# One chunk in 32 of the message gather fetched row by row by SyncE and ScalarE

## What was changed

The last chunk of slot 3 in each turn is no longer fetched by GpSimd. Its 128 rows are fetched by 128 DMAs of one row each, 64 issued by SyncE and 64 by ScalarE, into two buffers that alternate by turn. The source row comes from a register; eight registers are loaded from SBUF at a time. A part is 16 rows of an engine, and four parts make its share of a turn. In the loop each engine issues one part after each group's loads or relu. Ahead of the loop SyncE issues seven parts (112 rows) after the first four groups' loads; ScalarE issues four parts ahead of its first relu and three after its fourth. VectorE adds slot 3 in two instructions, of seven chunks and of one.

```diff
+HAND = P // 2
+HK = 8
+        def gathers(s):
+            return K - 1 if s == RING - 1 else K
+        class Hand:
+            def __init__(self, eng, who, name):
+                self.eng, self.who = eng, who
+                self.r = [eng.alloc_register(f"{name}_row{i}") for i in range(HK)]
+            def rows(self, j, part):
+                eng = self.eng
+                eng.wait_ge(hand_ids, 16)
+                if part == 0 and not (isinstance(j, int) and j == 0):
+                    eng.wait_ge(hand_in[self.who], j * (16 * HAND))
+                if part == 0 and not (isinstance(j, int) and j <= 1):
+                    eng.wait_ge(m_sum, j * RING - 2)
+                eng.sem_inc(passed, 1)
+                for at in range(part * HAND // 4, (part + 1) * HAND // 4, HK):
+                    eng.load(self.r, hand_i[self.who:self.who + 1, bass.ds(j, 1), at:at + HK]
+                             .rearrange("o j r -> o (j r)"))
+                    for i, r in enumerate(self.r):
+                        p = self.who * HAND + at + i
+                        eng.dma_start(hand[p:p + 1, bass.ds(j % 2, 1), :].rearrange("o j f -> o (j f)"),
+                                      table[bass.ds(eng.snap(r, min_val=0, max_val=NPAD - 1), 1), :]) \
+                            .then_inc(hand_in[self.who], 16)
 # SyncE
-                    sp.wait_ge(gathered[s], j * 16 * K)
+                    sp.wait_ge(gathered[s], j * (16 * gathers(s)))
+            by_hand = Hand(sp, 0, "sp")
+            sp.wait_ge(split, LAST.ended(LEAD))
+            sp.dma_start(hand_i, src_h).then_inc(hand_ids, 16)
             for s in range(RING):
                 group_loads(0, s, False)
             for s in (x1_out, tab_out, own_out):
                 sp.wait_ge(s, 16 * (NBK + 1))
             sp.dma_start(own[:, :], own_dram).then_inc(own_in, 16)
+            for part in range(4):
+                by_hand.rows(0, part)
+            for part in range(3):
+                by_hand.rows(1, part)
             with sp.Fori(1, SUPER) as j:
                 for s in range(RING):
                     group_loads(j, s, True)
+                    if s == 0:
+                        by_hand.rows(j, 3)
+                    else:
+                        by_hand.rows(j + 1, s - 1)
             sp.wait_ge(final_out, 16 * NB)
+            for s in hand_in:
+                sp.wait_ge(s, SUPER * 16 * HAND + 12 * HAND)
 # GpSimd
-                    for k in range(K):
+                    for k in range(gathers(s)):
 # ScalarE
+            by_hand = Hand(act, 1, "act")
+            act.wait_ge(tab_out, 16 * (NBK + 1))
             w.load(0)
+            for part in range(4):
+                by_hand.rows(0, part)
             for m in range(RING):
                 relu_group(m, m)
+            for part in range(3):
+                by_hand.rows(1, part)
             with act.Fori(1, SUPER) as j:
                 w.load(j)
                 for s in range(RING):
                     message_group(j * RING + s, s)
+                    if s == 0:
+                        by_hand.rows(j, 3)
+                    else:
+                        by_hand.rows(j + 1, s - 1)
 # VectorE
-            def add_rows(m, s):
+            def add_rows(m, s, m_super):
                 dve.wait_ge(m_done, m + 3)
-                dve.wait_ge(gathered[s], (m - s) * 32 + 16 * K)
+                n = gathers(s)
+                dve.wait_ge(gathered[s], (m - s) * (4 * n) + 16 * n)
                 r = rows_g[:, s, :, :].rearrange("p k f -> p (k f)")
-                dve.tensor_tensor(r, ps_m[s % 2][:, :], r, ALU.add).then_inc(m_sum, 1)
+                if n == K:
+                    dve.tensor_tensor(r, ps_m[s % 2][:, :], r, ALU.add).then_inc(m_sum, 1)
+                else:
+                    dve.tensor_tensor(r[:, 0:n * P], ps_m[s % 2][:, 0:n * P], r[:, 0:n * P], ALU.add)
+                    for h in hand_in:
+                        dve.wait_ge(h, (m - s) * (4 * HAND) + 16 * HAND)
+                    j = m_super
+                    dve.tensor_tensor(r[:, n * P:GE], ps_m[s % 2][:, n * P:GE],
+                                      hand[:, bass.ds(j % 2, 1), :].rearrange("p i f -> p (i f)"), ALU.add) \
+                        .then_inc(m_sum, 1)
```

More of the change, by code:

```diff
@@ L63, with gnn_kernel @@
 COLS = ["g0", "g1", "b0", "b1", "u_b1", "m_b2"]
-def gnn_kernel(nc, x, src_c, dst_c, dst_g, dst_r, edge_t, consts, codes, bases, pair_bases, mats, rows, cols, out):
+def gnn_kernel(nc, x, src_c, src_h, dst_c, dst_g, dst_r, edge_t, consts, codes, bases, pair_bases, mats, rows, cols, out):
     ctx = ExitStack()
@@ L125, in gnn_kernel @@
         urelu_b = small[:, 0:BW]
+        cut_s = BW + (SUPER + 1) * HAND
+        hand_i = small[0:2, BW:cut_s].bitcast(I32).rearrange("e (j r) -> e j r", r=HAND)
+        hand = small[:, cut_s:cut_s + 2 * D].rearrange("p (i f) -> p i f", i=2)
         flat = rows_g[:, :, :, :].rearrange("p r k f -> p (r k f)")
@@ L254, in gnn_kernel @@
         passed = sem("passed")
+        hand_ids, hand_in = sem("hand_ids"), [sem("hand_in0"), sem("hand_in1")]
         e_hot, e_summed, e_added = sem("e_hot"), sem("e_summed"), sem("e_added")
@@ L579, in group_loads @@
                 sp.dma_start(dtb[s % 2], dst_g[bass.ds(g, 1), :].partition_broadcast(P)).then_inc(dt_in[s % 2], 16)
+            by_hand = Hand(sp, 0, "sp")
+            sp.wait_ge(split, LAST.ended(LEAD))
+            sp.sem_inc(passed, 1)
+            sp.dma_start(hand_i, src_h).then_inc(hand_ids, 16)
             for s in range(RING):
@@ L1728, in update_step, with message_group @@
                     dve.tensor_tensor(blk(agg, b), ps_u[step][:, 0:BW], blk(cnt, b), ALU.add).then_inc(u_sb, 1)
-            def message_group(m, s, earlier=True, update=True):
+            def message_group(m, s, earlier=True, update=True, of=0):
                 hot_t_visits(m, s)
@@ L1738, in message_group @@
                     hot_visits(w.of(s - 1), m - 1)
-                add_rows(m, s)
+                add_rows(m, s, of)
             link(dve.tensor_copy(ps_iota, con[:, C_IOTA:C_IOTA + P]))
@@ L1752, in _ @@
                 for s in range(RING):
-                    message_group(j * RING + s, s)
+                    message_group(j * RING + s, s, of=j)
             hot_visits(w.of(RING - 1), NG - 1)
@@ L1794 @@
         "src_c": by_chunk(flat_src),
+        "src_h": np.ascontiguousarray(padded(flat_src.reshape(SUPER, RING * GE)[:, -P:], SUPER + 1)
+                                      .reshape(SUPER + 1, 2, HAND).transpose(1, 0, 2)),
         "dst_c": by_chunk(flat_dst),
```

## What the kernel has to compute

```
# after the GNN block: x1 [6250, 128]
m   = relu(x1[src] @ W_src + x1[dst] @ W_dst + edge_attr @ W_edge + b1)   # [106250, 128]
agg = segment_mean(m, dst, 6250)                 # then @ msg_w2 + msg_b2
u   = relu([x1, agg] @ upd_w1 + upd_b1) @ upd_w2 + upd_b2
out = x1 + u
```

## Baseline

| what | before |
| --- | --- |
| time, median of 3 (lowest to highest) | 2765.26 us (2764.11 to 2768.93) |
| profiled execution, its own time | 2763.45 us |
| its span and mean granted TensorE clock | 2761.7 us, 0.933 |
| PE busy | 2292.0 us (83%) |
| DVE busy | 1393.9 us (50%) |
| POOL busy | 1685.6 us (61%) |
| ACT busy | 646.4 us (23%) |
| 1800 to 2600 us: PE, DVE, POOL, ACT busy in each 200 us | 159 to 166, 91 to 94, 152, 21 to 23 us |

### One profiled run, no edit

The page is one execution under the profiler, slowest core; times in us unless marked ns, Lnnn a source line. Parts: engine busy times, 40 slices in busy tenths (PEclk is TensorE's granted clock), DMA queues, the critical chain, the costliest instruction groups (busy, mean ns, idle before and its releaser), DMA issues.

```text
span 2761.7 us, 71891 instructions
## 1 busy us (share of the span) xinstructions
PE 2292.0 (83%) x21578; PEld 1984.7 (72%) x21579; DVE 1393.9 (50%) x4711; ACT 646.4 (23%) x1306; POOL 1685.6 (61%) x1810
## 2 busy tenths in 40 slices
PE   2489988899887999997999996888887787878786
PEld 2346766677676888886888885777777777777775
DVE  8577877787752333332333333444454444444443
ACT  1156666676530001010111111111111111111110
POOL 2024444544436777756677766777777777777774
PEclk8699999999998999998999998998999998999998
DMA  4234344434455667665777666555555554555552
GB/s 128 82 111 157 124 138 154 151 117 157 153 173 196 223 239 242 237 204 189 245 245 235 230 226 210 160 158 157 163 172 153 160 169 143 171 158 172 152 162 83
DMA packets 253825, 476.52 MB, mean 173 GB/s; under 512 B 126846, under 2 KB 191756, under 8 KB 247147
## 3 DMA queue, kind: packets, MB, share of 16 engines
q1 hardware_dynamic: 172506, 325.70, 34.2%
q0 software_dynamic: 68400, 142.83, 18.8%
q10 hardware_dynamic: 12768, 6.42, 0.8%
HBM read 384.85 MB, written 89.95 MB: 172 GB/s over the span
## 4 chain that ended last, share of the span: by engine, by line
PE 29%; issue 17%; POOL 17%; DMA 16%; DVE 13%; DVEq 4%; ACT 1%; SPq 1%; ACTq 0%; POOLq 0%
PE ps_h L684 14%; POOL rows_g L659 12%; DMA own<-parts_dram,idxg 8%; POOL own L615 5%; DMA rows_g<-table,idx 4%; DMA idx<-src_c 3%; DVE own L1437 2%; PE ps_t L684 2%; DVE own L1449 2%; PE ps_b L988 2%; PE ps_x L988 2%; PE ps_x L684 2%; PE ps_h L960 1%; DVEq L411 1%; PE ps_b L684 1%
## 5 line engine op out<-in xcount | busy, mean ns | idle before, releaser
L615 POOL DMA_INDIRECT own<-parts_dram,idxg x816 | 784.8, 962 | 554.2 <-PE ps_h L684 304.1
L659 POOL DMA_INDIRECT rows_g<-table,idx x832 | 805.1, 968 | 263.5 <-issue 245.1
L684 PE MATMUL ps_h<-ring,tab 128*128 128x256 bf16 (+2 forms) x7497 | 928.9, 274 | 4.3 <-issue 2.2
L684 PEld LDWEIGHTS ps_h<-ring,tab 128*128 128x128 bf16 (+1 forms) x7497 | 719.6, 100 | 135.4 <-issue 17.3
L960 PE MATMUL ps_h<-onehot,tab 128*128 x2432 | 324.7, 295 | 74.8 <-issue 56.1
L960 PEld LDWEIGHTS ps_h<-onehot,tab 128*128 128x128 f32 x2432 | 306.5, 207 | 81.2 <-issue 80.1
L1211 ACT ACTIVATE tab<-rows_g 128x1024 f32<-128x1024 f32 x104 | 109.9, 1057 | 951.1 <-DVE rows_g L1709 937.2
L684 PE MATMUL ps_h<-onehot,own 128*128 128x128 bf16 x2448 | 191.3, 221 | 75.3 <-DMA own<-parts_dram,idxg 66.8
L1449 DVE TENSOR_SCALAR own<-iota,rows_g 128x392 bf16<-128x392 f16 x792 | 213.7, 324 | 62.1 <-issue 34.8
L684 PEld LDWEIGHTS ps_h<-onehot,own 128*128 128x128 bf16 x2448 | 162.4, 98 | 85.6 <-issue 48.8
L1684 DVE SCALAR_TENSOR_TENSOR onehot<-ps_t,con,dst_f 128x1024 f32 x152 | 194.2, 1278 | 8.4 <-issue 7.7
(11 more groups left out here) (203 smaller groups left out, 2666.0 us busy)
## 6 DMA issues: line engine op xcount, KB each, us to landing
ring<-adj_dram SPq DMA_DIRECT2D x32, 3136.0 KB
tab<-edge_t SPq DMA_DIRECT2D x104, 512.0 KB
tab<-dst_g SPq DMA_DIRECT2D x104, 512.0 KB
adj_dram<-ring SPq DMA_DIRECT2D x16, 3136.0 KB, 11.1
rows_g<-table,idx POOLq DMA_INDIRECT x832
own<-parts_dram,idxg POOLq DMA_INDIRECT x816
small<-xt_dram SPq DMA_DIRECT2D x48, 192.0 KB
parts_dram<-tab SPq DMA_DIRECT2D x96, 96.0 KB
```

The costliest lines, as they stand in the source:

```text
L615: pool.indirect_dma_start(rows3[:, s.slot(i), :], None, parts_dram[s.layer % 2], bass.IndirectOffsetOnAxis(ap=idxg[:, s.odd, i:i + 1], axi ...
L659: pool.indirect_dma_start(rows_g[:, s, k, :], None, table, bass.IndirectOffsetOnAxis(ap=idx[:, s, k:k + 1], axis=0),).then_inc(gathered[s] ...
L684: return nc.tensor.matmul(at, lhs, rhs, start=start, stop=stop, skip_group_check=True)
```

## Expected

GpSimd bounds the message stage before, SyncE after: 1759 us, plus 100 groups at 10.8 us, less the last part (9 us), plus about 49 us after the last load, is 2879 us; predicted 2880 us, range 2768 to 3040 us.

## Measured

The kernel now needs 22.6% more time.

| what | before | after |
| --- | --- | --- |
| time, median of 4 | 2765.37 us | 3393.52 us (3387.66 to 3396.27) |
| ratio | 1 | 1.2263, 95% interval 1.2245 to 1.2282 |
| profiled execution, its own time | 2763.45 us | 3393.57 us |
| its span and granted TensorE clock | 2761.7 us, 0.933 | 3391.8 us, 0.863 |
| POOL busy | 1685.6 us | 1663.3 us |

A forecast was written before the change was run, and what follows sets the result against it.

The forecast's parts named there:

- Direction and mechanism: Message stage: GpSimd bounds before; SyncE's row issues become the bound, ScalarE just under; chance of slower 0.84.
- What is taken away, 33 us: GpSimd in the message stage: 26 gathers fewer at 1.27 us, all on the path, leaving 9.85 us a group.
- The stall at the start: Ahead of SyncE's loop: 112 rows delay group 4's indices 63 us to about 1759 us; GpSimd stalls about 45 us.
- SyncE's issue time in the loop: SyncE's loop: 0.56 us a row, address work and register loads included, so 9.0 us for 16 rows a group.
- the forecast of 10.8: SyncE's loop, us a group: 9.0 us of row issues plus 1.8 us for its own three issues.
- The range: Whole kernel: 2768 to 3040 us; 0.50 us a row gives about 2773 us, 0.65 us about 3030 us.

## Afterwards

### Why the prediction was wrong in size though right in kind

- **Direction and mechanism: right.** The prediction said that GpSimd bounds the message stage, that SyncE becomes the bound through the time it takes to issue rows, and that ScalarE comes just under it. After the change SyncE has no wait left from 2000 to 3200 us, where it waited 567 us of 800 before, and GpSimd fell from 709 gathers in 900 us to 418. With SyncE's rows alone the kernel took 3388 us and with ScalarE's alone 3358 us, beside 3394 us with both.
- **What is taken away, 33 us: right.** With the 26 gathers gone and no row fetched in their place, the time was 2736 us, 34 us (28 to 39) under the 2770 us of the kernel before in the same comparison.
- **The stall at the start, group 4's indices at about 1759 us and 45 us of GpSimd idle: right.** They were issued at 1758.95 us and GpSimd stood 46.75 us. With only the rows ahead of the loop issued the time was 2782 us, 47 us above the one with none.
- **The step that failed: SyncE's issue time in the loop, "I estimate 0.56 us a row, so 9.0 us for the 16 rows".** It holds ahead of the loop, at 61.30 us for 112 rows, 0.55 us each. In the loop the same 16 rows span 12.9 us, and the group takes 16.0 us, not 10.8. Over 100 groups the 5.2 us make 520 us, which is the miss (3394 against 2880). The estimate was built from issues in which at most one side's address came from a register, 0.34 us each, and took the rest for small arithmetic; that a destination from a register makes the issue itself longer was not in it, and 16 times 0.32 us are 5.1 us of the 5.2. With the destination fixed a group took about 11.0 us, near the forecast of 10.8. The range reached only to 0.65 us a row.
- **The main cause of the measured outcome:** SyncE and ScalarE each issue 16 one-row DMAs a group in series, at 0.55 us an issue plus 0.23 us to the next, and two register loads of 0.53 us; with SyncE's own three issues that makes 16.0 us a group, where GpSimd needed 10.2 us. Of the 0.55 us, 0.32 us come with a destination worked out from the loop's counter (`j % 2`): with every row of the loop sent to one fixed buffer, an issue took 0.23 us, a group about 11.0 us and the kernel 2888 us; with the source fixed instead, an issue still took 0.53 us and the kernel 3078 us (one run each). With such a destination a row also went in 32 packets, and in 2 with a fixed one; the runs don't show how much of the 0.32 us belongs to the address and how much to that.
- **The account:** 2736 us without rows, plus 47 us of stall, plus 100 groups at 16.0 instead of 9.85 us (615 us; the 9.85 us are the 10.17 us of before times 31/32) is 3398 us, beside 3394 us measured.
- Even at the cheap issue of 0.23 us the change would not have paid: 2888 us is 118 us above before. SyncE would have to issue its 16 rows and three loads within 9.85 us, ScalarE its 16 rows and its relu, and the 112 rows ahead of the loop would have to stand somewhere else; no run did that.

The Trainium skill, DMA: Bandwidth & Descriptors, in its section on the anatomy of one DMA on GpSimd's path, puts the sequencer's dispatch at about 50 ns. These rows were issued by SyncE and ScalarE, and for them the traces show more: no form of one-row issue had a median under 0.217 us, and in the loop it was 0.55 us. An estimate from that page's figure, 16 x 50 ns = 0.8 us a group, would make this change look harmless; the measurement decides.

### What to carry to other kernels

Many small DMAs are paid for in the issuing engine's own time, in series; multiply the time of one issue of exactly the same form (fixed or register address on each side) by the count and compare with the engine's slack in each period of the loop, not with its busy share. If buffers alternate in a loop, unrolling it by two would make the destinations constants; the unrolled loop was not run, but the fixed form was worth 0.32 us an issue here. And work placed ahead of a loop on the engine that feeds the bound is paid beyond what the bound still has in hand: of some 60 us of row issues 47 us were in the time. When an address form changes, compare the packet counts too: here they showed a row cut in 16, which the issue's name and size did not.

### What the runs showed of the hardware that was not expected

- A DMA issue by SyncE or ScalarE took 217 to 240 ns (medians) for one row with a fixed destination in SBUF and a source row from a register, 248 and 271 ns with both fixed, and 526 to 552 ns where the destination's address came from a register, with the source in a register or fixed.
- A load of eight registers from SBUF took 0.53 us of SyncE's time in the changed kernel, and 0.69 us with the destination fixed.
- A row of 512 bytes from the table to a fixed place in SBUF went as one packet of 512 bytes and one of 4. With the destination from a register the same row went as 16 packets of 32 bytes and 16 of 4: 102,848 more packets on the two engines' queues than without rows, for 3,424 row DMAs, of which the 224 ahead of the loop took 2 each and the 3,200 in it 32 each. (26 turns need 3,328 rows; the loop also issues 96 for a turn that does not come.) The Trainium skill, DMA: Bandwidth & Descriptors, says in its section on why a DMA increments its semaphore by 16 that software can split a contiguous pattern of one dimension so that it sprays over up to 16 engines. The 16 packets of the register form fit that; the fixed form was not split, and the runs don't show why.
- TensorE's granted clock was lower where it was busy for less: 0.93 of full speed as a mean from 1800 to 2600 us before, with PE busy 646.9 us of the 800, and 0.80 in the same stretch after, with PE busy 469.9 us. The same matmuls took 2411.5 us of PE instead of 2292.0 over the whole kernel. The time isn't explained by it, because TensorE waited for SyncE's loads all through.
